# GpSimd's work in a fused attention and expert kernel: one-column wait instructions dropped and its list reordered, expert scaling moved to ScalarE, sequences taken last to first

**Profile.** One profiled execution on the slowest core, in us unless ns is written; L12 is line 12 of the kernel. 1 busy time (PEld: TensorE's weight loads), 2 busy tenths in 40 slices (PEclk: granted clock), 3 DMA queues, 4 the chain that ended last, 5 costly groups with the idle time before them and its releaser, 6 DMA issues.

```text
span 1523.9 us, 24425 instructions
## 1 busy us (share of the span) xinstructions
PE 1318.8 (87%) x10088; PEld 855.0 (56%) x10088; DVE 969.9 (64%) x1441; ACT 393.3 (26%) x521; POOL 676.3 (44%) x935
## 2 busy tenths in 40 slices
PE   6999999788889888988898799879987998799875
PEld 5888887554357435743564366436643664366433
DVE  4888887655847574757575657475757575747563
ACT  2222212112321332133213321332133213321231
POOL 0365566415651474147414731473147314731473
PEclk9999999899999999999999999999999999999988
DMA  6243331557723671467236723572357235723512
GB/s 188 83 147 106 138 111 57 188 171 232 245 63 93 210 265 55 93 208 261 68 100 209 234 72 102 194 242 66 98 194 251 60 97 193 260 55 75 182 51 31
DMA packets 142094, 218.92 MB, mean 144 GB/s; under 512 B 21200, under 2 KB 88272, under 8 KB 141952
## 3 DMA queue, kind: packets, MB, share of 16 engines
q1 hardware_dynamic: 125872, 191.76, 36.4%
q0 software_dynamic: 16112, 25.61, 9.4%
HBM read 183.64 MB, written 33.98 MB: 143 GB/s over the span
## 4 chain that ended last, share of the span: by engine, by line
PE 37%; POOL 25%; DVE 10%; ACT 5%; issue 4%; DMA 0%; POOLq 0%; ACTq 0%; DVEq 0%
POOL qk L892 14%; PE ring L1319 13%; DVE peak L1094 5%; ACT prob L965 4%; PE ring L1232 4%; POOL pool_idle L836 4%; POOL prob L883 3%; PE ring L1247 3%; PE o_bank L55 3%; DVE ring L1089 3%; PE eb L1307 2%; POOL out_rows L872 2%; PE ring L1353 2%; PE sum_bank L1295 2%; PE ring L1218 2%
## 5 line engine op out<-in xcount | busy, mean ns | idle before, releaser
L836 POOL TENSOR_TENSOR pool_idle<-pool_zero 128x1 f32<-128x1 f32 x391 | 112.8, 292 | 669.5 <-ACT prob L965 295.9
L1089 DVE TENSOR_TENSOR ring<-ring,mask 128x512 f32<-128x512 f32 (+1 forms) x96 | 84.2, 877 | 227.5 <-PE ring L1232 227.5
L965 ACT ACTIVATE prob<-ring 128x2048 f32<-128x2048 f32 (+1 forms) x96 | 152.9, 1593 | 238.8 <-PE ring L1251 238.8
L1094 DVE TENSOR_REDUCE peak<-ring 128x4 f32<-128x2048 f32 (+3 forms) x128 | 187.9, 1489 | 3.3
L1112 DVE RECIPROCAL t<-sum_bank 128x256 f32<-128x256 f32 x64 | 109.9, 1738 | 93.6 <-PE sum_bank L1295 93.6
L75 POOL DMA_INDIRECT slots<-entry,row_u x128 | 135.9, 1062 | 37.3 <-issue 37.3
L1319 PE MATMUL ring<-w_h,xo_h 128*128 128x512 f32 x288 | 119.3, 414 | 0.0
L892 POOL TENSOR_TENSOR qk<-qk,prob 128x512 f32<-128x512 f32 x64 | 115.9, 1811 | 0.0
L1197 PE MATMUL ea<-wgu,xeT 128*64 128x384 f32 x512 | 109.1, 505 | 6.7 <-ACT xeT L935 6.7
L1319 PE MATMUL ring<-w_h,xo_l 128*128 128x512 f32 x288 | 114.5, 397 | 0.0
L1319 PE MATMUL ring<-w_l,xo_h 128*128 128x512 f32 x288 | 114.0, 396 | 0.0
(11 more groups left out here) (194 smaller groups left out, 2853.1 us busy)
## 6 DMA issues: line engine op xcount, KB each, us to landing
wgu<-in_w_gate SPq DMA_DIRECT2D x128, 384.0 KB, 5.1
wgu<-in_w_up SPq DMA_DIRECT2D x128, 384.0 KB, 6.2
wdn<-in_w_down SPq DMA_DIRECT2D x64, 768.0 KB, 5.9
x_in<-in_x SPq DMA_DIRECT2D x8, 1024.0 KB, 5.8
xn_rows<-xn SPq DMA_DIRECT2D x8, 1024.0 KB, 4.6
out_rows<-y_out SPq DMA_DIRECT2D x32, 256.0 KB, 2.1
x_rows<-xn_rows SPq DMA_DIRECT2D x8, 1024.0 KB, 13.0
out_rows<-prob POOLq DMA_DIRECT2D x8, 1024.0 KB, 13.4
```

The costliest lines, as they stand in the source:

```text
L836: nc.gpsimd.tensor_tensor(pool_idle[:, n:n + 1], pool_zero[:, 0:1], pool_zero[:, 1:2], ALU.add)
L965: nc.scalar.activation(prob[:, :, to:to + width], ring[:, :, 0:width], ACT.Exp, scale=SCALE)\
L1089: nc.vector.tensor_tensor(diagonal, diagonal, mask[:, 0:own * P].unsqueeze(1).to_broadcast([P, GH, own * P]), ALU.add)\
L1094: nc.vector.tensor_reduce(peak[:, t], ring[:, :, col:col + width], AX_X, ALU.max)\
```

**Timings so far.**

| what | value |
|---|---|
| time, median of 3 runs | 1529.31 us (1529.28 to 1534.09) |
| the profiled execution: its time, its span | 1525.64 us, 1523.9 us |
| TensorE busy | 1318.8 us (87%) |
| VectorE busy | 969.9 us (64%) |
| GpSimd busy | 676.3 us (44%) |
| ScalarE busy | 393.3 us (26%) |
| one-column wait instructions (L836) | 391, mean 292 ns |
| share of GpSimd in the chain that ended last | 25% |

**Reference program.**

```python
x = L0_attn_hidden_states                     # (8, 512, 512) f32
xn = _layernorm(x, axis=-1)
x = x + _L0_attn_ref(xn, Wq, Wk, Wv, Wo) + _L0_ffn_ref(xn, w_router, w_gate, ..., w_sh_down)
# attention: 16 heads of 32, softmax over q k^T / sqrt(32) with a causal mask, then Wo
# routed:    x_ec = xn[tok_ec]; y = (silu(x_ec @ w_gate) * (x_ec @ w_up)) @ w_down
#            combined.at[tok_ec].add(y * w_ec)
# shared:    combined + silu(xn @ w_sh_gate) * (xn @ w_sh_up) @ w_sh_down
```

**Patch.** Stage two's one-column additions on GpSimd (`take_wait`) go, so the waits stand on the working instructions. In a group's GpSimd list the gather goes to the end, and the scatter moves ahead of the second `add_keys`. The scaling of the experts' rows by their weights (`expert_out`) moves from VectorE to ScalarE. Stage two takes sequence 7 first, and the transposed parts `xT` that stage one left of it serve as its `xo`; the load of the next rows is issued a group earlier.

```diff
@@ build
+        xT = [sbw(f"xT_{a}", [P, KC, S], F32R) for a in "hl"]
@@ stage_two
-        xo = [sb(f"xo_{a}", [P, KC, S], F32R) for a in "hl"]
+        xo = xT
@@ sync
-                sp.dma_start(x_rows[:], xnv[bass.ds(n, 1)].rearrange("o p t c -> p (o t) c")).then_inc(x_in, 16)
-            load_x(0)
+                sp.dma_start(x_rows[:], xnv[B - 1 - n]).then_inc(x_in, 16)
...
-                    if g == 2 and more:
-                        sp.wait_ge(xo_hi, START + KC * (i + 1))
+                    if g == 1 and more:
+                        if i:
+                            sp.wait_ge(x_full, START + KC * i)
                         load_x(i + 1)
@@ gpsimd
-            def take_wait():
-                n = next(pool_cells)
-                nc.gpsimd.tensor_tensor(pool_idle[:, n:n + 1], pool_zero[:, 0:1], pool_zero[:, 1:2], ALU.add)
...
                         add_keys(g - 1, keys(0, 1), keys(1, 1), rest, 0)
-                        add_keys(g - 1, rest[:, :, 2 * P:], keys(3, 3), rest[:, :, 2 * P:], 1)
                     if 0 < g < NG:
                         scatter(g)
-                    if g < NG and (g + 2 < PAIRS or more):
-                        gather(i, g + 2)
                     if g:
+                        add_keys(g - 1, rest[:, :, 2 * P:], keys(3, 3), rest[:, :, 2 * P:], 1)
                         causal(g - 1, 2)
                         add_keys(g - 1, rest[:, :, P:], keys(2, 2), rest[:, :, P:], 2)
                     if 0 < g < NG:
                         add_expert(g, 1)
+                    if g < NG and (g + 2 < PAIRS or more):
+                        gather(i, g + 2)
...
-                nc.gpsimd.dma_start(ov[bass.ds(i, 1)].rearrange("o p t c -> p (o t) c"), wo_out[:],
+                nc.gpsimd.dma_start(ov[B - 1 - i], wo_out[:],
@@ scalar
+                def expert_out(g):
+                    act.wait_ge(ye_full, START + PAIRS * i + g + 1)
+                    act.wait_ge(added, FIRST + 16 * (ADDS * i + 2 * g))
+                    nc.scalar.activation(ye[:], eb[:], ACT.Copy, scale=table[:, i * PAIRS + g, 1:2]).then_inc(ye_ready, 1)
...
-                if is_first(i):
-                    for k in range(KC):
-                        x_high(0, k)
...
                 value(1)
...
+                expert_out(0)
                 value(2)
...
                         if pair:
                             expert_turned(i, g)
+                    if 0 < g < NG:
+                        expert_out(g)
                     if g < NG and (g + 1 < PAIRS or more):
                         expert_rows(i, g + 1)
@@ vector: expert_out and the first sequence's x_low go
-                    if m == 5 and not is_first(i):
-                        expert_out(0)
...
                         peaks(g, 1)
-                    if 0 < g < NG:
-                        expert_out(g)
@@ tensor: the first sequence's transposes go
                 if is_first(i):
                     pe.wait_ge(wo_ready, START + NT)
-                    for k in range(KC):
-                        turn_x(0, k)
                 project(*TILES[0])
```

More of the change, by code:

```diff
@@ L68, in build @@
         entry = sbw("entry", [P, 2, NT * TOPK, 2])
-        stage_one(nc, d, ident, w_parts, row_u, entry)
-        stage_two(nc, d, ident, w_parts, row_u, entry)
+        stage_one(nc, d, ident, w_parts, xT, row_u, entry)
+        stage_two(nc, d, ident, w_parts, xT, row_u, entry)
 def list_entry(nc, d, row_u, entry, u, k):
@@ L77, in list_entry, with stage_one @@
         in_=entry[:, u, k, :], in_offset=None)
-def stage_one(nc, d, ident, w_parts, row_u, entry):
+def stage_one(nc, d, ident, w_parts, xT, row_u, entry):
     with ExitStack() as ctx:
@@ L106, in stage_one @@
         xn = sb("xn", [P, NT, H])
-        xT = [sb(f"xT_{a}", [P, KC, S], F32R) for a in "hl"]
         h = sb("h", [P, 2, S])
@@ L586, in _, with stage_two @@
             both(sequence, pe)
-def stage_two(nc, d, ident, w_parts, row_u, entry):
+def stage_two(nc, d, ident, w_parts, xT, row_u, entry):
     with ExitStack() as ctx:
@@ L642, in stage_two @@
         pool_zero = sb("pool_zero", [P, 2])
-        pool_idle = sb("pool_idle2", [P, 64])
         const_in, const_set, pool_const = sem("const_in2"), sem("const_set"), sem("pool_const2")
@@ L831, in _ @@
                 list_entry(nc, d, row_u, entry, 1, k).then_inc(lists_done, 16)
-            def take_wait():
-                n = next(pool_cells)
-                nc.gpsimd.tensor_tensor(pool_idle[:, n:n + 1], pool_zero[:, 0:1], pool_zero[:, 1:2], ALU.add)
-            pool_cells = None
             NOW = 2 * PAIRS
@@ L844, in gather @@
                 pool.wait_ge(xeT_full, START + PAIRS * i + g)
-                take_wait()
                 nc.gpsimd.tensor_copy(now_g[:], row_g[:, bass.ds(i * PAIRS + g, 1)]).then_inc(now_set, 1)
                 pool.wait_ge(now_set, START + NOW * i + next(now_count))
-                take_wait()
                 nc.gpsimd.indirect_dma_start(
@@ L853, in sequence @@
             def sequence(i, more):
-                nonlocal pool_cells, now_count
-                pool_cells = iter(range(pool_idle.shape[1]))
+                nonlocal now_count
                 now_count = iter(range(1 if is_first(i) else 3, NOW + 3))
@@ L907, in sequence @@
                         causal(g - 1, 1)
-                        if g >= 2 or type(i) is not int or i:
+                        if g >= 2 or i:
                             pool.wait_ge(sum_done, START + NG * i + g - 1)
-                            take_wait()
                         add_keys(g - 1, keys(0, 1), keys(1, 1), rest, 0)
-                        add_keys(g - 1, rest[:, :, 2 * P:], keys(3, 3), rest[:, :, 2 * P:], 1)
                     if 0 < g < NG:
                         scatter(g)
-                    if g < NG and (g + 2 < PAIRS or more):
-                        gather(i, g + 2)
                     if g:
+                        add_keys(g - 1, rest[:, :, 2 * P:], keys(3, 3), rest[:, :, 2 * P:], 1)
                         causal(g - 1, 2)
@@ L948, in x_high @@
                 def x_high(n, k):
-                    act.wait_ge(x_full, START + KC * n + k + 1)
+                    act.wait_ge(x_full, START + KC * (n - 1) + k + 1)
                     nc.scalar.activation(xo[0][:, k], X_BANKS[k][:], ACT.Copy).then_inc(xo_hi, 1)
@@ L1048, in x_low @@
                 def x_low(n, k):
-                    dve.wait_ge(xo_hi, START + KC * n + k + 1)
+                    dve.wait_ge(xo_hi, START + KC * (n - 1) + k + 1)
                     nc.vector.tensor_tensor(xo[1][:, k], X_BANKS[k][:], xo[0][:, k].bitcast(F32), ALU.subtract)\
@@ L1124, in heads_low @@
                         .then_inc(o_lo, 1)
[L1126 to L1132, removed]
-                    for k in range(KC):
-                        x_low(0, k)
                 for m in range(len(TILES)):
@@ L1315, in project @@
                     for k in range(KC):
-                        if first:
-                            pe.wait_ge(xo_lo, START + KC * i + k + 1)
+                        if first and i:
+                            pe.wait_ge(xo_lo, START + KC * (i - 1) + k + 1)
                         for a, c in ((0, 0), (0, 1), (1, 0)):
@@ L1332, in turn_x @@
                     if k == 0:
-                        pe.wait_ge(x_in, START + 16 * (n + 1))
+                        pe.wait_ge(x_in, START + 16 * n)
                     if k == 3:
-                        pe.wait_ge(xo_lo, START + KC * n + 1)
-                    elif not is_first(n):
+                        pe.wait_ge(xo_lo, START + KC * (n - 1) + 1)
+                    else:
                         pe.wait_ge(*[(heT_ready, START + PAIRS * n + 1), (o_inv, START + 2 * NG * n),
```

**Estimate beforehand.** TensorE was taken as near its limit, standing still for GpSimd's sums over keys. 7.2 us times eight sequences, 58 us, plus 7 us at stage two's start gave 65 us: 1464 us, 8 in 10 between 1440 and 1488.

**Outcome.** The kernel now needs 4.6% less time.

The changed kernel takes 1460.69 us (median of 4 runs, 1458.26 to 1462.73), the kernel before beside it 1530.69 us: a ratio of 0.9539, 95% interval 0.9515 to 0.9563. The profiled execution after has a span of 1456.1 us, 67.8 us less than before.

A forecast was written before the change was run, and what follows sets the result against it.

The forecast's parts named there:

- The gather leaves the path, 2.0 us a group: GpSimd's list in a head group: from the end of the scatter to the next masking, 2.0 us leave the path.
- The wait instructions, about 1 us a group, "most of it hidden": GpSimd in stage two: removing them saves an estimated 1 us a group, from their mean of 292 ns, most of it hidden.
- about 3 us: GpSimd's part gets this much shorter in each of three groups with scatter and gather, under 1 us in the fourth.
- A wait can't give more than itself, 6.2 us a sequence: TensorE's waits for the sums over keys, averaging 1.8 us: three give 5.4 us, the last 0.8 us.
- One microsecond a sequence from VectorE, with the scaling on ScalarE: TensorE waits 4.9 us a sequence for VectorE's peaks; moving the scaling to ScalarE wins back 1 us.
- The slower outcome that was feared: ScalarE's in-order waits delay exponentials, 4 us in each of 24 groups, ending near 1560 us; chance of slower 0.04.
- Seven microseconds at the start of stage two: Load and transposes of 9.4 us go; 7 us counted, as the experts' lists may be waited for in the first sequence.
- 7.2 us a sequence: Stage two: the forecast gain per sequence from shorter waits for sums and VectorE's relief, times eight, 58 us.

**Why the prediction was right in its total and where its terms were off.**

**The main cause.** In each head group TensorE stood still until GpSimd had added up the key tiles, and the change shortened GpSimd's path from the group's second exponential to its last key addition from 14.1 us to 11.15 us. TensorE's waits for those sums fell from 53.8 to 11.8 us in stage two, and its standstill there by 41.2 us. That it is this path, the single parts show: without the one-column wait instructions alone the path took 12.85 us, the waits were 35.0 us and the kernel took 1478.0 us instead of 1531.7; with the new order of GpSimd's list alone these were 12.2 us, 25.3 us and 1491.5 us instead of 1531.3. The two gains add up to 93.5 us where the whole change gave 70.0, so they overlap. The waits for the sums fell by 18.8 and 28.5 us alone and by 42.0 us in the changed kernel, those for masked tiles by 11.4 and 6.7 us alone and by 11.3 us, and TensorE's busy time in stage two by 18.1 and 12.9 us alone and by 26.6 us (3.7 of it the transposes): less in all three than the two parts alone add up to.

**The gather leaves the path, 2.0 us a group: right in length, but its price was left out.** The path took 14.1 us before and 12.2 us with the new order alone, 1.9 us less. The sum counted all of this as time won, up to 1.8 us a wait. With the order alone the waits for the sums fell by 28.5 / 8 = 3.6 us a sequence and not by 5.4, and a new wait came up, 17.8 / 8 = 2.2 us a sequence, because the gathered rows come later: the gather now stands behind a scatter that waits for the landing of the one before it. With the gather alone put back in the changed kernel this wait, 9.6 us there, was gone, the waits for the sums rose by 22.7 us, and the kernel took 1474.4 us, 14 us more.

**The wait instructions, about 1 us a group, "most of it hidden": right in length, wrong on hiding.** The path took 12.85 instead of 14.1 us when they alone were taken out, and 12.2 instead of 11.15 us when they were put back in the changed kernel. With the gather's 2.0 us this gives the "about 3 us" that the sum went on with, and the path did lose 3.0 us (0.7 us in the fourth group, forecast as under 1). But hidden they were not: put back in the changed kernel they cost 28 us (1488.8 us), and taken out alone they gave 53.7 us, more than any other part. That is not for a larger share in the path, which the new order shortened more (on average over the four groups by 1.4 us against 1.2). Their removal alone brought no wait for gathered rows (17.8 us with the new order alone), took more off the waits for masked tiles (down to 1.5 us, 6.2 with the new order alone) and more off the busy time. The trace has 0.14 us from the start of a one-column addition to the start of the masking behind it (946.49 to 946.63). The Trainium skill ("GPSIMD Engine Reference", section "2.1 Instruction dispatch") has every GpSimd instruction broadcast to the engine's cores and dispatched there by software before its loop runs; the trace agrees in that an instruction of one column still has a cost, but which of these stages takes the 0.14 us, no run shows.

**A wait can't give more than itself, 6.2 us a sequence: nearly right.** The forecast took 5.4 us from three groups' waits and 0.8 us from the fourth's. Measured were 42.0 / 8 = 5.3 us for the sums, and the fourth group still waits, 1.6 us in the sequence looked at. Not in the forecast were the waits for masked tiles, 11.3 / 8 = 1.4 us less, the new wait for gathered rows, 9.6 / 8 = 1.2 us, and longer waits for exponentials, 7.2 / 8 = 0.9 us.

**One microsecond a sequence from VectorE, with the scaling on ScalarE: wrong.** The waits for VectorE's peaks fell by 2.6 us in all eight sequences together, and with the scaling back on VectorE the kernel took 1459.3 us, the same. The slower outcome that was feared, exponentials held up behind the scaling on ScalarE, did not come: TensorE's waits for exponentials are longer than before (12.6 against 5.4 us), but they are 12.7 us with the scaling back on VectorE, so the scaling is not what lengthens them.

**Seven microseconds at the start of stage two: mis-sized.** Load and transposes had taken 9.4 us, and 7 us were counted. The projections started 6.2 us earlier than before, since TensorE first had to wait for SyncE to set up the stage, and then the experts' lists, whose last 16 indirect DMAs GpSimd issues one after the other, were not ready: VectorE waited 4.68 us for them, and the first expert's product came at 321.12, only 0.7 us before its time in the kernel before (321.85). Against the changed kernel with the first sequence loaded and transposed again, 1.65 us of 7.95 were left at that product. The whole kernel took 1463.5 us then, 2.9 us more, with overlapping intervals.

**TensorE's clock: missing from the sum.** In the fourth to seventh sequence before, the granted clock was 0.97 or 0.98, in all middle sequences after 1.00. TensorE's busy time shows it: in the six middle sequences together 794.7 us before, and 6 x 129.66 = 778.0 us if each had been like the one that ran at 1.00, so some 17 us went to the lower level. (After, the six take 772.0 us; the 1 us a sequence that is left, 129.66 against 128.7 at the same clock, was not traced further.) Where it fell is seen in the trace before (slices of 1.5 us, columns as in the rows by stretch above):

```profile
1130.00:1131.50 1.50, 0.23 (x6) 0.00 (x0) 0.00 (x0) 0.90 (x1) 1.50 (x1) 1.00 0.36 135
1131.50:1133.00 1.50, 0.78 (x8) 0.16 (x8) 0.00 (x0) 0.00 (x0) 1.35 (x3) 1.00 0.00 0
1133.00:1134.50 1.50, 1.50 (x19) 1.32 (x19) 0.00 (x0) 0.49 (x1) 1.50 (x3) 0.64 0.04 11
1134.50:1136.00 1.50, 1.50 (x18) 0.96 (x16) 0.59 (x1) 0.00 (x0) 0.24 (x1) 0.50 0.74 87
```

TensorE works 1.01 of 3.0 us while GpSimd adds up the keys, and then, fully busy, gets half its clock, 1.2 instead of 2.4 GHz. The Trainium skill ("TensorE: Matmul & The Clock Gate", section "What's actually happening") describes a gate with these two levels that goes by how busy the array has been; the trace agrees, with 0.50 and 1.00 as the levels and the low one behind the standstill. That the shorter waits are what kept the clock up is likely but not shown, and their total does not decide it: with the gather put back in the changed kernel the waits for the sums were 34.5 us and five of the six middle sequences kept 1.00, with the new order alone they were 25.3 us and four of the six fell below. The sequence with the clock at 1.00 before (149.73 us, after 142.76) shows what the change gives without the clock, 7.0 us, where 7.2 us a sequence had been forecast.

So the total, 65 us forecast and 70 us measured, was right in part by luck. The shorter path was sized well, and so was its worth a sequence, though there a forgotten gain (masked tiles) stands against forgotten costs (gathered rows, exponentials). The start of stage two gave almost nothing of its 7 us, and the clock gave some 17 us that no term had named.

**What to carry to other kernels.**

A small instruction that only takes a wait is not hidden when it stands on the path that another engine waits for; count them along the chain, from the releaser's end to the last result, and not by their share of busy time. When work is moved to the end of an engine's list, look for who waits for that work (here TensorE, for the gathered rows). When two parts of a change shorten the same wait, price each alone and both together, as their gains overlap. When an engine's first work is moved ahead, look for what else the stage waits for in its first pass (here the experts' lists), and when TensorE's waits fall away, look whether its busy time fell too, as it did here with the clock.

**What the runs showed of the hardware that was not expected.**

A one-column addition on GpSimd held back the instruction behind it by 0.14 us though its span is 0.18 to 0.19 us; without it the masking started 0.06 us after the exponential that it waited for (1076.22 to 1076.28), with it 0.21 us (946.42 to 946.63). TensorE's clock fell to the lower level behind short waits: in stage two before, none was over 2.8 us but the one for the first rows (11.1 us). A scatter that adds expert rows in HBM took 6.33 us to land in the stretch shown, far longer than the 1.45 us that its issue occupied GpSimd; the median of the 64 such scatters is 3.8 us.
